# C laid out by transfers through DRAM, eight driven inputs on TensorE instead of six, and an earlier start

**Profiler page.** One profiled execution on the slowest core, in us unless ns is written; L12 is line 12 of the kernel. 1 busy time (PEld: TensorE's weight loads), 2 busy tenths in 40 slices (PEclk: granted clock), 3 DMA queues, 4 the chain that ended last, 5 costly groups with the idle time before them and its releaser, 6 DMA issues.

```text
span 157.3 us, 3765 instructions; the slowest of 8 cores (154.5 to 157.3 us)
## 1 busy us (share of the span) xinstructions
PE 143.7 (91%) x1522; PEld 104.2 (66%) x1522; DVE 126.2 (80%) x217; ACT 91.0 (58%) x216; POOL 63.5 (40%) x58
## 2 busy tenths in 40 slices
PE   6879989999999999999978787887989999999992
PEld 2268765777979979887767565563648448444791
DVE  1375998479587866788878789999999999999773
ACT  3244696326453353046388859999999996911020
POOL 8013039103437595401000000547548888989000
PEclk9999999999999999999999689999999999999999
DMA  5767200000000000000000000000000000000002
GB/s 77 209 160 145 66 0 2 4 0 6 4 0 4 4 4 0 4 4 0 4 0 0 0 0 4 0 0 0 0 4 2 0 0 0 0 0 4 0 0 67
DMA packets 5537, 3.07 MB, mean 20 GB/s; under 512 B 2192, under 2 KB 5264, under 8 KB 5520
## 3 DMA queue, kind: packets, MB, share of 16 engines
q1 hardware_dynamic: 5520, 2.84, 8.1%
HBM read 2.57 MB, written 0.26 MB: 18 GB/s over the span
## 4 chain that ended last, share of the span: by engine, by line
PE 65%; DVE 16%; ACT 7%; DMA 3%; POOL 3%; issue 3%; SPq 1%; DVEq 0%; POOLq 0%
PE PS L678 15%; PE PS L477 14%; PE PS L632 6%; DMA tb<-in_tab 3%; PE PS L574 3%; ACT arena L820 3%; DVE arena L1321 3%; PE PS L514 3%; PE PS L639 3%; PE PS L598 3%; PE PS L520 2%; POOL arena L1045 2%; POOL work L1030 1%; DVE PS L1305 1%; PE PS L441 1%
## 5 line engine op out<-in xcount | busy, mean ns | idle before, releaser
L1045 POOL TENSOR_TENSOR arena<-arena,c_sb 128x1024 f32<-128x1024 f32 x15 | 35.2, 2365 | 36.6 <-DVE arena L1321 31.5
L1321 DVE TENSOR_TENSOR_SCAN arena<-arena,PS 128x1024 f32<-128x1024 f32 x16 | 35.9, 2276 | 0.2
L477 PEld LDWEIGHTS PS<-work 64*64 64x64 f32 x832 | 27.4, 133 | 4.3 <-issue 3.7
L477 PE MATMUL PS<-work 64*64 64x72 f32 x832 | 29.5, 225 | 0.2 <-DVE work L1154 0.2
L678 PE MATMUL PS<-arena,tb 128*128 128x512 f32 x60 | 28.1, 599 | 1.4 <-POOL arena L1045 1.4
L926 ACT ACTIVATE arena<-delta,negA 128x255 f32<-128x255 f32 x64 | 26.6, 498 | 0.0
L1030 POOL TENSOR_TENSOR work<-work 128x576 f32<-128x576 f32 (+1 forms) x12 | 14.6, 1227 | 20.8 <-DVE work L1154 20.7
L678 PEld LDWEIGHTS PS<-arena,tb 128*128 128x128 f32 x60 | 10.5, 190 | 11.2 <-issue 8.1
L772 ACT ACTIVATE chains<-mv,tb 128x2 f32<-128x2 f32 x8 | 2.4, 294 | 17.7 <-DVE mv L1066 12.7
L1305 DVE TENSOR_TENSOR PS<-PS,du 128x1024 f32<-128x1024 f32 x10 | 11.9, 1221 | 0.4 <-PE PS L639 0.2
L765 ACT ACTIVATE work<-work 128x576 f32<-128x576 f32 (+1 forms) x12 | 7.3, 606 | 8.4 <-DVE work L1162 8.4
(11 more groups left out here) (181 smaller groups left out, 245.3 us busy)
## 6 DMA issues: line engine op xcount, KB each, us to landing
df<-in_dft SPq DMA_DIRECT2D x1, 320.0 KB, 4.9
xin<-in_L_attn_a_x SPq DMA_DIRECT2D x2, 128.0 KB, 3.4
win<-in_L_attn_b_W_in SPq DMA_DIRECT2D x1, 256.0 KB, 6.0
convw_b<-in_L_attn_b_conv_w SPq DMA_DIRECT2D x1, 256.0 KB, 6.1
xT<-in_xT SPq DMA_DIRECT2D x2, 128.0 KB, 3.5
out_x<-m_xn SPq DMA_DIRECT2D x2, 128.0 KB, 1.9
wqkv<-in_L_attn_a_W_attn SPq DMA_DIRECT2D x1, 192.0 KB, 5.3
turned<-in_turned SPq DMA_DIRECT2D x1, 192.0 KB, 5.8
```

The costliest lines, as they stand in the source:

```text
L477: mm = pe.matmul(pairs(b)[h, q, c0:ZC], lhs[b][h, q, 0:NL], rhs[b][h, q, c0:ZC], start=True, stop=True)
L1045: pool.tensor_tensor(hc[b][:, k % 2].rearrange("p d n t -> p d (n t)"), hst[b][:, k % 2].rearrange("p d n t -> p d (n t)"), c_sb[b][:, k % ...
L1321: dve.tensor_tensor_scan(flat(hst[b][:, k % 2]), flat(dA[b][:, k % 2]), flat(driven(b)), 0.0, ALU.mult, ALU.add).then_inc(E["h_ready"][b], 1)
```

**Timings so far.**

| | before |
|---|---|
| median time of 3 runs | 158.66 us (158.44 to 159.05) |
| profiled execution | 159.08 us, span 157.3 us on its slowest core |
| PE busy over the span | 143.7 us (91%) |
| DVE busy over the span | 126.2 us (80%) |
| ACT, POOL busy over the span | 91.0 us, 63.5 us |
| 115 to 125 us: PE, DVE, ACT, POOL busy | 10.00, 9.83, 9.91, 7.36 us |
| 125 to 135 us: the same | 10.00, 9.87, 8.61, 9.02 us |
| 135 to 145 us: the same | 10.00, 9.83, 3.91, 9.21 us |
| 105 to 115 us: PE, DVE busy | 7.99, 10.00 us |
| granted clock from 85 to 95 us, else | 0.83, 1.00 |

**Task.**

```python
x = x + attention(layernorm(x), W_attn, W_proj)          # 16 heads, 64 landmarks, 6 iterations of an inverse
x = x + ffn(layernorm(x), w_re, w_im, bias)
x = x + mamba(layernorm(x), W_in, conv_w, conv_b, W_x, W_dt, b_dt, A_log, D, W_out)
x = x + ffn(layernorm(x), w_re, w_im, bias)              # x: 16 x 256 x 128

def attention(...):
    L = softmax(q @ k_l^T);  K = softmax(q_l @ k_l^T);  N = softmax(q_l @ k^T)
    V = K^T / denom
    for _ in range(6):
        KV = K @ V
        V = 0.25 * V @ (13 I - KV @ (15 I - KV @ (7 I - KV)))
    return (L @ (V @ (N @ v))) @ W_proj

def mamba(...):
    u = silu(conv(x @ W_in[:, :256]) + conv_b);  res = x @ W_in[:, 256:]
    delta, Bm, Cm = split(u @ W_x, [64, 80])             # Bm, Cm: 16 values a row
    delta = softplus(delta @ W_dt + b_dt);  A = -exp(A_log)
    for t:                                               # 256 steps, state 256 x 16
        state = exp(delta[t] * A) * state + delta[t] * Bm[t] * u[t]
        y[t]  = (state * Cm[t]).sum(over the 16)
    return ((y + u * D) * silu(res)) @ W_out
```

**Patch.** Rows of C no longer pass through TensorE and ScalarE for every unit. ScalarE copies all 16 rows of C once for each sequence (`bc_out`), a transfer writes them to DRAM, and eight transfers read two rows each, spread over the 128 partitions, into a ring of four slots. GpSimd and VectorE take C from there. `PE_UNITS` names one unit more for each sequence. At the start the identity comes by a transfer of its own on ScalarE's queue, the constants of the first norm are set by VectorE instead of read from the table, the rest of the table comes after the attention weights, the other weights are issued only once the input has landed, and 9 and 1 idle matmuls take the place of 14 and 2. The order of the steps is a new one in every stage; the attention's work itself is unchanged. Some semaphores are merged.

```diff
-IDLE = {"x": (14, 0), "xn": (2, 0), "K": (0, 0), "N": (0, 0), "Y0": (0, 0), "square": (0,) * 2 * NITER,
+NB = PARTS * NS
+C0 = 64
+SLOTS = 4
+
+IDLE = {"x": (9, 0), "xn": (1, 0), "K": (0, 0), "N": (0, 0), "Y0": (0, 0), "square": (0,) * 2 * NITER,
         "cube": (0,) * 2 * NITER, "proj": (0, 0), "norm": (0, 0), "conv": (0, 0),
         "delta": (0, 0), "b": (0, 0)}
 SPARE = B - 1
 POOL_UNITS = (range(NU), range(NU - 1))
-PE_UNITS = ((2, 4, 6), (1, 3, 5))
+PE_UNITS = ((1, 2, 4, 6), (1, 3, 5, 6))
...
@@ -325,8 +331,10 @@
         def _(sp):
             for b in range(B):
                 sp.dma_start(xin[:, b], x[b].rearrange("(t p) c -> p t c", p=P)).then_inc(x_in[b], 16)
-            sp.dma_start(tb[:, :], tab).then_inc(I["tab_in"], 16)
             sp.dma_start(wqkv[:, :], W_attn).then_inc(I["qkv_in"], 16)
+            sp.dma_start(tb[:, P:], tab[:, P:]).then_inc(I["tab_in"], 16)
+
+            sp.wait_ge(x_in[B - 1], 16)
             for dst, src in ((df[:, :], dft), (wre[:, :], w_re), (wim[:, :], w_im), (wproj[:, :], W_proj),
...
+            def write_c(b, _):
+                sp.wait_ge(S["c_rows_ready"], b + 1)
+                sp.dma_start(c_dram[b], c_rows[b][C0:C0 + NS, :]).then_inc(E["c_written"][b], 16)
+
+            def read_c(b, k):
+                if k == 0:
+                    sp.wait_ge(E["c_written"][b], 16)
+                if k >= SLOTS:
+                    sp.wait_ge(E["hc_ready"][b], k - SLOTS + 1)
+                sp.dma_start(c_ring[b][:, k % SLOTS, :, :], c_dram[b, NQ * k:NQ * (k + 1), :].rearrange("(a n) t -> a n t", a=1)
+                             .broadcast_to([P, NQ, T])).then_inc(c_in[b][k % SLOTS], 16)
+
+            steps = {"write_c": write_c, "read_c": read_c}
+            for step, b, n in steps_of("SP"):
+                steps[step](b, n)
...
-            def pick(b, k, s):
-                for n in range(NQ):
-                    mm = pe.matmul(bank(b, 1)[:, n * T:(n + 1) * T], pick_s[:, s, NQ * k + n, :], bcs[b][:, :],
-                                   start=True, stop=True)
-                return mm
-
             def pick_b(b, k):
-                if k == 0:
-
+                done = [j for j in range(k) if j not in PE_UNITS[b]]
+                if done:
+
+                    pe.wait_ge(E["dBu_ready"][b], done[-1] + 1)
+                else:
                     keep_busy(bank(b, 2), IDLE["b"][b])
                     pe.wait_ge(S["bc_ready"], b + 1)
-                else:
-
-                    pe.wait_ge(E["c_ready"][b], k)
-                pick(b, k, 0).then_inc(E["b_ps"][b], 1)
-
-            def pick_c(b, k):
-
-                if k not in PE_UNITS[b]:
-                    pe.wait_ge(E["dBu_ready"][b], k + 1)
-                elif k == 0:
-                    pe.wait_ge(S["bc_ready"], b + 1)
-                else:
-                    pe.wait_ge(E["c_ready"][b], k)
-                pick(b, k, 1).then_inc(E["c_ps"][b], 1)
+                    pe.wait_ge(S["c_rows_ready"], b + 1)
+                for n in range(NQ):
+                    mm = pe.matmul(bank(b, 1)[:, n * T:(n + 1) * T], pick_s[:, NQ * k + n, :], bcs[b][:, :],
+                                   start=True, stop=True)
+                mm.then_inc(E["b_ps"][b], 1)
...
@@ -759,6 +772,7 @@
 
         @block.scalar
         def _(act):
+            act.dma_start(tb[:, 0:P], tab[:, 0:P]).then_inc(I["ident_in"], 16)
             act.preload_act_table_set("natural_log_exp_and_others")
...
             def bc_out(b, _):
                 act.wait_ge(S["bc_ps"], b + 1)
                 copy(bT[b][:, :, :], bank(b, 1)[:, T:T + TT * NS].rearrange("p (t n) -> p t n", t=TT))
-                copy(bch[b][:, :], bank(b, 1)[0:NBC, 0:T]).then_inc(S["bc_hi"], 1)
+                copy(bch[b][:, :], bank(b, 1)[0:NB, 0:T]).then_inc(S["bc_hi"], 1)
+                copy(c_rows[b][C0:C0 + NS, :], bank(b, 1)[C0:C0 + NS, 0:T]).then_inc(S["c_rows_ready"], 1)
...
-            def c_out(b, k):
-                act.wait_ge(E["c_ps"][b], k + 1)
-                if k >= 2:
-
-                    act.wait_ge(E["hc_ready"][b], k - 1)
-                copy(c_sb[b][:, k % 2, :, :], bank(b, 1).rearrange("p (n t) -> p n t", t=T)
-                     ).then_inc(E["c_ready"][b], 1)
...
             def times_c(b, k):
                 pool.wait_ge(E["h_ready"][b], k + 1)
-                pool.wait_ge(E["c_ready"][b], k + 1)
+                pool.wait_ge(c_in[b][k % SLOTS], 16 * (k // SLOTS + 1))
                 if k >= 2:
 
                     pool.wait_ge(E["sum_ps"][b], k - 1)
                 pool.tensor_tensor(hc[b][:, k % 2].rearrange("p d n t -> p d (n t)"),
                                    hst[b][:, k % 2].rearrange("p d n t -> p d (n t)"),
-                                   c_sb[b][:, k % 2].rearrange("p n t -> p (n t)").unsqueeze(1)
+                                   c_ring[b][:, k % SLOTS].rearrange("p n t -> p (n t)").unsqueeze(1)
                                    .broadcast_to([P, DT, NQ * T]), ALU.mult).then_inc(E["hc_ready"][b], 1)
...
             def last_times_c(b, k):
                 dve.wait_ge(E["h_ready"][b], k + 1)
-                dve.wait_ge(E["c_ps"][b], k + 1)
+                dve.wait_ge(c_in[b][k % SLOTS], 16 * (k // SLOTS + 1))
 
                 dve.wait_ge(E["sum_ps"][b], k - 1)
                 for d in range(DT):
                     for n in range(NQ):
                         dve.tensor_tensor(hc[b][:, k % 2, d, n, :], hst[b][:, k % 2, d, n, :],
-                                          bank(b, 1)[:, n * T:(n + 1) * T], ALU.mult).then_inc(E["last_hc"][b], 1)
...
             def first_norm(b, _):
                 refine(0, b, rs[0][b], newton[0][b], mv[0][b][:, :, 1])
-                if b == 0:
-                    dve.wait_ge(I["tab_in"], 16)
                 normalise(a_xn[b], xin[:, b], mv[0][b], rs[0][b], 0, S["a_xn_ready"])
 
             dve.memset(idle[:, :], 0.0).then_inc(I["idle_ready"], 1)
+            dve.memset(eps_c[:, :], EPS)
+            dve.memset(one_c[:, :], 1.0).then_inc(I["idle_ready"], 1)
```

The order of TensorE's steps, before and after, in the part around the scan (`c` are the picks of C):

```diff
-        norm/0 fold_late/0 conv/0 proj/1 f/1 res/0 x2T/0 delta/0 bc/0 norm/1 conv/1 res/1 b.0/0 x2T/1 duT/0 c.0/0
-        delta/1 b.1/0 bc/1 c.1/0 sum.0/0 drive.2/0 c.2/0 b.0/1 b.3/0 sum.1/0 duT/1 c.0/1 sum.2/0 c.3/0 drive.1/1 c.1/1
-        c.4/0 b.2/1 sum.0/1 c.2/1 drive.4/0 c.3/1 b.5/0 drive.3/1 sum.3/0 b.4/1 sum.1/1 sum.4/0 c.5/0 sum.2/1
-        drive.6/0 c.6/0 c.4/1 drive.5/1 c.5/1 sum.3/1 b.7/0 b.6/1 sum.4/1 c.6/1 sum.5/0 sum.6/0 b.7/1 c.7/0 sum.5/1
-        sum.6/1 c.7/1 sum.7/0 sum.7/1 out/0 out/1 g/0 g/1
+        L_sums/1 L_values/1 norm/0 fold_late/0 conv/0 proj/1 res/0 f/1 x2T/0 delta/0 bc/0 norm/1 conv/1 res/1 x2T/1
+        b.0/0 duT/0 delta/1 drive.1/0 bc/1 sum.0/0 b.0/1 b.3/0 duT/1 drive.2/0 b.2/1 drive.1/1 sum.0/1 sum.1/0 b.5/0
+        b.4/1 sum.1/1 drive.3/1 sum.2/0 drive.4/0 sum.2/1 sum.3/0 sum.3/1 drive.5/1 sum.4/0 drive.6/0 b.7/0 b.7/1
+        drive.6/1 sum.5/0 sum.4/1 sum.5/1 sum.6/0 sum.6/1 sum.7/0 sum.7/1 out/0 out/1 g/0 g/1
```

More of the change, by code:

```diff
@@ L41 @@
 ORDER = {
+    "SP": """
+        write_c/0 read_c.0/0 read_c.1/0 read_c.2/0 read_c.3/0 write_c/1 read_c.0/1 read_c.1/1 read_c.2/1 read_c.3/1
+        read_c.4/0 read_c.4/1 read_c.5/0 read_c.5/1 read_c.6/0 read_c.6/1 read_c.7/0 read_c.7/1
+    """,
     "PE": """
-        xn/0 xn/1 landmarks/0 landmarks/1 K/0 v/0 K/1 N.0/0 v/1 N.1/0 N.0/1 N.1/1 NT.0/0 NT.1/0 NT.0/1 sums/0 NT.1/1
-        sums/1 N_values/0 N_values/1 w/0 turn_weights/0 w/1 Y0/0 L.0/0 fold_back/0 Y0/1 fold_projections/0 square.0/0
@@ L50 @@
-        c.4/0 b.2/1 sum.0/1 c.2/1 drive.4/0 c.3/1 b.5/0 drive.3/1 sum.3/0 b.4/1 sum.1/1 sum.4/0 c.5/0 sum.2/1
-        drive.6/0 c.6/0 c.4/1 drive.5/1 c.5/1 sum.3/1 b.7/0 b.6/1 sum.4/1 c.6/1 sum.5/0 sum.6/0 b.7/1 c.7/0 sum.5/1
-        sum.6/1 c.7/1 sum.7/0 sum.7/1 out/0 out/1 g/0 g/1
+        xn/0 landmarks/0 xn/1 v/0 K/0 landmarks/1 N.0/0 K/1 v/1 N.1/0 N.0/1 NT.0/0 N.1/1 NT.1/0 sums/0 NT.0/1
+        N_values/0 NT.1/1 sums/1 w/0 N_values/1 turn_weights/0 w/1 Y0/0 L.0/0 fold_back/0 Y0/1 square.0/0 square.0/1
@@ L58 @@
[L58 to L62, removed]
+        rstd0/0 xn/0 rstd0/1 landmarks/0 q/0 v/0 xn/1 q/1 landmarks/1 K_exp/0 v/1 N.0/0 K_exp/1 N.1/0 NT.0/0 N.0/1
@@ new lines @@
+        NT.1/0 N.1/1 NT.0/1 w/0 NT.1/1 w/1 turn_weights/0 Yc.0/0 Yc.0/1 fold_back/0 fold_projections/0 Yc.1/0 Yc.1/1
+        L_sub.0/0 L_sub.0/1 LT.0/0 Yc.2/0 Yc.2/1 Yc.3/0 Yc.3/1 Yc.4/0 LT.0/1 Yc.4/1 L_sub.1/0 L_sub.1/1 LT.1/0 Yc.5/0
+        L_sums/0 proj/0 LT.1/1 Yc.5/1 stats/0 L_sums/1 norm/0 fold_late/0 conv/0 v_gate/0 res/0 proj/1 x2T/0
+        res_gate/0 delta/0 stats/1 soft/0 bc/0 norm/1 diag.1/0 decay.0/0 conv/1 res/1 v_gate/1 duT/0 res_gate/1
+        decay.1/0 x2T/1 delta/1 decay.2/0 bc/1 soft/1 diag.2/0 decay.0/1 diag.1/1 duT/1 diag.3/1 decay.1/1 diag.4/0
@@ L63 @@
+        decay.2/1 decay.3/0 diag.6/0 decay.4/0 decay.3/1 diag.5/1 diag.6/1 decay.4/1 decay.5/0 decay.5/1 decay.6/0
+        decay.7/0 decay.6/1 decay.7/1 out/0 out/1
     """,
```

(56 more changed lines are left out.)

98 lines of the change are left out of this document (48 added, 50 removed).

**After the run.** The kernel now needs 0.86% less time.

| | before | after |
|---|---|---|
| median of all 20 runs of each, first measurement | 158.94 us | 158.72 us |
| ratio of the times, first measurement | 1 | 0.9914 (0.9885 to 0.9944) |
| ratio, the same kernel measured again | 1 | 0.9958 (0.9920 to 0.9997) |
| profiled execution | 159.08 us, span 157.3 us | 157.06 us, span 155.3 us |
| spans of its eight cores | 154.5 to 157.3 us | 152.0 to 155.3 us |

The kernel was forecast to take 155.2 us (152.9 to 157.6 us). It is faster, by 0.9% and, measured again, by 0.4%: 1.4 and 0.7 us. The ratios leave out runs with a disturbed die and those over 1.5% longer than the fastest of their kernel, 12 of the 20 of the kernel after in the first measurement, which the medians hold. The page of the kernel after, its slowest core: busy time, the granted clock in the 40 slices, and the groups that answer to those of before.

The account below looks back on a forecast made before the run. The prediction took the start, which everything hangs on, and the scan, with TensorE and VectorE both nearly full, to set the time. 158.7 - 2.0 (start) - 1.5 (scan) = 155.2 us, range 152.9 to 157.6 us.

Parts of the forecast that it names:

- The start is worth 2.0 us, carried to the scan: Start: first norm and transposes can begin up to 2.5 us earlier; 2.0 us taken, kept through the attention.
- The new order of the attention is zero, give or take 1 us: Attention stage: work kept, TensorE busy throughout; the new order counted as zero, give or take 1 us.
- VectorE gives up two products of 1.22 us, of which 1.5 us reach the end: Scan: VectorE makes two of ten driven inputs fewer, 2.4 us of work; 1.5 us taken as gain.
- TensorE is as tight as VectorE: Scan: TensorE loses 4.0 us of picks, takes 3.5 us of driven inputs, gaining only 0.5 us; both engines tight.
- The rival, rows of C come late, 0.3 us a unit over sixteen units: Scan: late C reads make GpSimd hold up the scan, guessed 0.3 us a unit, ending at 160 us; slower: 0.09.

Follow-up runs that it names:

- six units: The changed kernel with unit 1 of sequence 0 and unit 6 of sequence 1 getting their driven inputs from VectorE again; 158.25 us, 0.9969 of the kernel before.

**Why the prediction was wrong.**

The forecast was 155.2 us, 3.5 us less than before, in a range of 152.9 to 157.6 us; measured were reductions of 1.4 us and, again, 0.7 us. The direction was right and the size was not.

**The main cause.** On a core whose clock does not fall the change does bring most of what was forecast: such cores span 152.1 to 152.2 us against 154.8 us before, 2.6 us less. The metric is the slowest of eight cores, and there the change costs clock: 22% to 27% of the cores now have a mean granted clock under 0.983, against 2% to 3% before, and only 16% to 22% are at 0.995 or more, against 60%. The slowest core is then 155.6 to 155.7 us against 156.4 us on average. That gaps of TensorE ahead of and within the last preparation of the scan do this was shown by filling them: eleven idle matmuls in three gaps, nothing else, raised the share of cores at 0.995 or more from 22% to 90% and took the ratio to before from 0.9958 to 0.9866, though a core at full clock became no faster (152.3 us). This is the step that failed first: the prediction put the clock at nothing and gave no reason, although the profile of before showed a granted clock of 0.83 from 85 to 95 us. Two more parts of the miss are told below: the scan's gain, taken as 1.5 us, was 0.58 us, and rows of C came late on some cores.

Where it came from: with the picks of C gone, the piece in which TensorE waits for the gated input of sequence 1 is 1.86 us in one, where it had been 0.77 and 0.49 us around a pick. On two of eight cores of the profiled run the granted clock fell to 0.50 within that piece, some 1.2 us after its start, and stayed there for 6.8 us; the second scan begins 7.0 us behind the first and not 4.4 us, and the scan takes 52.4 to 52.6 us instead of 49.8 us. With six idle matmuls in that piece alone, no core of the profiled run fell there, and the scan took 50.4 us at most. The Trainium skill ("TensorE: Matmul & The Clock Gate", section "What's actually happening") says that the clock gate sets the clock by how busy TensorE has been recently; the traces agree in that the clock fell to 0.50 within or behind idle pieces and stayed at 1.00 there once they were filled. It also says that the gate's clockwork does not restart with the kernel, which would fit that cores with the same gaps fall or do not fall; no run here shows that by itself.

**Step by step.**

- *The start is worth 2.0 us, carried to the scan.* Nearly right for a core at full clock, and wrong for the slowest. The first transposes came 1.75 us earlier on average (7.75 to 6.00 us). With the start put back a core at full clock took 153.7 us instead of 152.1 us, so 1.6 us arrive at the end. But the slowest core took 155.8 us there on average, against 155.6 and 155.7 us with the early start, and the ratio was 0.9966 against 0.9914 and 0.9958, so hardly any of it was measured. One part of this can be seen: one of eight cores in the profiled run, and one in the next, lost the clock between 8 and 12 us too, the first of them behind gaps of 1.07 and 0.61 us around the first transposes, and had its head start cut to nearly nothing (the first product of the inverse at 30.3 and 30.0 us, where the other cores were at 28.2 to 28.8 us). No core fell there in the profiled runs of the kernel before and with the start put back.
- *The new order of the attention is zero, give or take 1 us.* Right: 63.18 us became 62.90 us from the first product of the inverse to the first scan, 0.3 us less.
- *VectorE gives up two products of 1.22 us, of which 1.5 us reach the end.* This step failed: 0.58 us did (50.38 to 49.80 us). VectorE's busy time fell by 2.10 us, and its idle time rose by 1.52 us; the one new wait is 1.57 us. Unit 1 of sequence 0 comes right behind unit 0 with no scan of the other sequence between them, and the PSUM buffer is the same; there a product on VectorE costs 1.2 us and the one on TensorE 2.0 us, with VectorE waiting. With this one unit put back on VectorE the stretch was 49.51 us, 0.29 us shorter; with unit 6 of sequence 1 put back as well it was 51.08 us, 1.57 us longer. The prediction had both units at one price; moving the first to TensorE made the scan 0.3 us longer, moving the second made it up to 1.6 us shorter, of which 0.56 us are a wait that my order of its pick of B added. The rows that the prediction went by began at 102 us, behind the head of the scan, where this wait stands.
- *TensorE is as tight as VectorE.* Half right. Moving unit 6 of sequence 1 back to VectorE took 1.73 us of matmuls off TensorE and made the stretch 1.57 us longer, so VectorE's work sets the length there. But TensorE has little to spare: where late rows of C made GpSimd 1.0 and 1.8 us late, the stretch was 0.7 and 1.5 us longer.
- *The rival, rows of C come late, 0.3 us a unit over sixteen units.* It came about on some cores, once and not for every unit. The first rows of sequence 1 are written and read back one behind the other, and GpSimd waited for them on two of eight cores of the profiled run, and on fourteen of 40 in the five profiled runs with both added units on TensorE. The stretch of the scan grew by 0.2 to 1.5 us there. In four of these five runs the slowest core was among them, with 0.4 to 0.8 us of it, so by the traces late rows are a second part of the miss. They cost it without any fall too: with the start put back a core at a clock of 1.000 took 155.1 us, where cores with the rows in time took 153.6 to 153.8 us. With unit 1 of sequence 0 back on VectorE the rows are written 1.0 us earlier, and none of the 16 cores of two profiled runs waited for them. For later units GpSimd waited for VectorE's scans and TensorE's sums, not for a transfer. No run changed the transfers alone.

**What stays open.** With the start put back only 6% of the cores were under 0.983, and 60% at 0.995 or more as in the kernel before, although the same wait of 1.86 us is in the kernel and two of eight cores of its profiled run did fall within it, for 3.4 us each. The earlier start may have a part in the falls beyond those at the start itself, or the chip may: this run was on another chip than the changed kernel, and no run here tells. The effect of the transfers of C alone on the scan was not isolated either: with six units the stretch was 51.08 us and not 50.38 us, in an order of steps that was not the old one.
